# Attention scores of two key tiles made together in four row groups, with one wider shift per tile

**Trace summary.** The page is one execution under the profiler, slowest core; times in us unless marked ns, Lnnn a source line. Parts: engine busy times, 40 slices in busy tenths (PEclk is TensorE's granted clock), DMA queues, the critical chain, the costliest instruction groups (busy, mean ns, idle before and its releaser), DMA issues. The chain is left out here.

```text
span 1545.7 us, 34902 instructions
## 1 busy us (share of the span) xinstructions
PE 1385.5 (90%) x12768; PEld 1020.4 (66%) x12768; DVE 1244.9 (81%) x1686; ACT 1151.2 (74%) x2975; POOL 1104.1 (71%) x1093
## 2 busy tenths in 40 slices
PE   6999999999999999998877777777777899999995
PEld 5888888888888888876433333333333678888884
DVE  4888888888888888897879999999999644666664
ACT  5877777777777777773789999999999334555552
POOL 2987877778888887863569999999999452444441
PEclk9999999999999999999999999999999999999998
DMA  4224121111111111002755030020000016889884
GB/s 132 58 65 109 43 76 44 44 37 43 38 38 40 41 37 44 16 1 29 211 128 88 3 46 1 6 43 2 1 1 1 1 49 249 298 311 302 313 304 148
DMA packets 106868, 133.01 MB, mean 86 GB/s; under 512 B 43274, under 2 KB 97617, under 8 KB 103256
## 3 DMA queue, kind: packets, MB, share of 16 engines
q1 hardware_dynamic: 96872, 61.61, 16.6%
q0 software_dynamic: 9840, 69.36, 12.7%
HBM read 110.47 MB, written 14.49 MB: 81 GB/s over the span
## 5 line engine op out<-in xcount | busy, mean ns | idle before, releaser
L573 POOL TENSOR_TENSOR half<-prob 128x512 f32<-128x512 f32 (+1 forms) x208 | 263.7, 1268 | 124.7 <-ACT prob L614 122.5
L737 DVE TENSOR_REDUCE mx<-ps_s 128x16 fp32r<-128x1024 f32 (+1 forms) x208 | 254.3, 1223 | 90.9 <-PE ps_s L664 90.6
L608 ACT ACTIVATE prob<-ps_s,mx 128x64 f32<-128x64 f32 (+1 forms) x832 | 195.4, 332 | 148.6 <-issue 129.5
L1407 DVE TENSOR_TENSOR state<-ps_u,state 128x1024 f32<-128x1024 f32 x252 | 297.3, 1220 | 7.0 <-POOL state L1270 3.0
L1365 PE MATMUL ps_y<-state,cz 128*32 128x256 f32 x2048 | 247.3, 384 | 1.8 <-DVE zs L1387 1.0
L664 PE MATMUL ps_s<-qbd,kT 64*128 64x256 f32 (+1 forms) x1664 | 234.8, 401 | 0.2
L1365 PEld LDWEIGHTS ps_y<-state,cz 128*32 128x32 f32 x2048 | 108.9, 110 | 105.6 <-issue 29.1
L1347 PE MATMUL ps_u<-x_rows,b_diag 48*128 48x256 bf16 x1024 | 78.3, 272 | 108.6 <-DVE state L1407 105.3
L664 PEld LDWEIGHTS ps_s<-qbd,kT 64*128 64x128 f32 (+1 forms) x1664 | 139.9, 182 | 45.8 <-issue 21.2
L1286 ACT ACTIVATE ps_a<-A,dt 128x256 f32<-128x256 f32 x378 | 160.2, 465 | 10.3 <-DVE state L1403 10.2
L578 POOL TENSOR_TENSOR quarter<-half 128x256 f32<-128x256 f32 (+1 forms) x208 | 153.4, 738 | 16.3
(11 more groups left out here) (267 smaller groups left out, 3608.5 us busy)
## 6 DMA issues: line engine op xcount, KB each, us to landing
raw<-in_ctxT_dram SPq DMA_DIRECT2D x80, 268.0 KB, 2.8
x_rows<-ssm_x SPq DMA_DIRECT2D x96, 64.0 KB
raw<-in_ctxT_dram SPq DMA_DIRECT2D x16, 261.0 KB, 2.8
b_diag<-blank SPq DMA_DIRECT2D x2, 2048.0 KB, 9.0
slot_rows<-blank SPq DMA_DIRECT2D x1, 3483.0 KB, 16.9
xg<-slot_rows SPq DMA_DIRECT2D x27, 128.0 KB, 5.4
ssm_x<-xp SPq DMA_DIRECT2D x6, 384.0 KB, 4.1
back<-y_slots SPq DMA_DIRECT2D x8, 256.0 KB, 4.4
```

The costliest lines, as they stand in the source:

```text
L573: pool.tensor_tensor(half[0:rows, :, :], prob[0:rows, g % SLOTS, :, 0:L // 2], prob[0:rows, g % SLOTS, :, L // 2:L], ALU.add).then_inc(hal ...
L608: nc.scalar.activation(prob[0:rows, g % SLOTS, h, :], part[:, h, :], ACT.Exp, bias=minus_max[0:rows, g % 2, h:h + 1])
L737: nc.vector.tensor_reduce(mx[0:rows, g % 2, :], part, AX_X, ALU.max, negate=True)\
L1407: nc.vector.tensor_tensor(h, flat(ps_u[k % 2][:, :, :]), h, ALU.add).then_inc(state_ready, 1)
```

**Starting point.**

- runs: 1549.56 us median of 3 (1547.29 to 1550.11)
- profiled execution: 1547.42 us; its span, first to last instruction, 1545.7 us
- busy in that span: PE 1385.5 (90%), DVE 1244.9 (81%), ACT 1151.2 (74%), POOL 1104.1 (71%)
- mean granted TensorE clock: 0.990
- attention's score products: 31.9 to 703.5 us of the span

**Task.**

```python
q = (queries @ Wq + bq).reshape(N, L, H, D)     # N 16, L 64, H 16, D 16
k = (keys @ Wk + bk).reshape(N, S, H, D)        # S 1601
v = (values @ Wv + bv).reshape(N, S, H, D)
sm = jnp.einsum('nlhd,nshd->nlhs', q, k) / math.sqrt(D)
sm = jax.nn.softmax(sm, axis=1)
attn = jnp.einsum('nlhs,nshd->nlhd', sm, v).reshape(N, L, H * D)
return attn @ Wo + bo
```

**Modification.**

- Scores are made for both tiles of a pair in one call, after both tiles of the pair before were read. Each product now covers two heads: 32 contraction rows, 128 moving columns. The 16 products come in two turns of eight. Within a turn the even and the odd tile use different quarters of the array's rows, so four row groups write four different banks; the second turn swaps the quarters and waits on `scores_ready` for the first to end.
- The shift covers heads 8 to 15: 512 columns, the whole second bank. The four biased exponentials go; one exponential of 512 columns remains on the second bank (`exponential_shifted`), followed later by that of the subtracted half (`exponential_rest`).
- The order of every engine's work in a pair changes. VectorE takes both maxima, then both subtractions. ScalarE: bias, even shifted exponential, both job copies, odd shifted exponential, both plain exponentials, split of a chunk. TensorE: first job, even shift, second job, odd shift, values, scores of the next pair, outputs.

```diff
--- before.py
+++ after.py
@@ -41,8 +41,7 @@
 NK = KD * NCH
 RAW = 3
 SLOTS = 8
-SHIFTED = slice(8, 12)
-DIRECT = range(12, 16)
+SHIFTED = slice(8, 16)
 
 
 DI, NS, NH, HD = 512, 64, 8, 64
@@ -597,18 +596,17 @@
                     act.wait_ge(v_product, last_pair(n - 2, c) + 1)
                 raise_chunk(act, nc, a, n, c)
 
-            def exponential(g):
+            def exponential_shifted(g):
                 n, t, rows = tile(g)
-                act.wait_ge(max_ready, g + 1)
                 act.wait_ge(shifted, g + 1)
                 if g >= SLOTS:
                     act.wait_ge(pv_done, g - SLOTS + 1)
                 part = ps_s[g % 2][0:rows, :, :].rearrange("p c (h l) -> p (c h) l", h=HC)
-                for h in DIRECT:
-                    nc.scalar.activation(prob[0:rows, g % SLOTS, h, :], part[:, h, :], ACT.Exp,
-                                         bias=minus_max[0:rows, g % 2, h:h + 1])
                 nc.scalar.activation(prob[0:rows, g % SLOTS, SHIFTED, :], part[:, SHIFTED, :], ACT.Exp)\
                     .then_inc(direct_done, 1)
+
+            def exponential_rest(g):
+                n, t, rows = tile(g)
                 act.wait_ge(sub_ready, g + 1)
                 rest = prob[0:rows, g % SLOTS, 0:HC, :]
                 nc.scalar.activation(rest, rest, ACT.Exp).then_inc(exp_ready, 1)
@@ -624,17 +622,15 @@
             for i in range(PAIRS):
                 if i:
                     put_bias(i - 1)
-                exponential(2 * i)
+                exponential_shifted(2 * i)
+                for kind, n, j in jobs_of(i):
+                    job(m, kind, n, j)
+                    m += 1
+                exponential_shifted(2 * i + 1)
+                exponential_rest(2 * i)
+                exponential_rest(2 * i + 1)
                 for n, c in splits_of(i):
                     split(n, c)
-                first, second = halves(jobs_of(i))
-                for kind, n, j in first:
-                    job(m, kind, n, j)
-                    m += 1
-                exponential(2 * i + 1)
-                for kind, n, j in second:
-                    job(m, kind, n, j)
-                    m += 1
             put_bias(PAIRS - 1)
 
         @block.tensor
@@ -649,23 +645,34 @@
                 else:
                     query_product(nc, sb, a, ps_k[m % 2], n, j).then_inc(product, 1)
 
-            def scores(g):
-                n, t, rows = tile(g)
-                if t == 0:
-                    if n:
-                        pe.wait_ge(taken, jobs_until("k", n))
-                    pe.wait_ge(qbd_ready, (n + 1) * KD)
-                if g >= 2:
-                    pe.wait_ge(sub_ready, g - 1)
-                    pe.wait_ge(direct_done, g - 1)
-                for c in range(KD):
-                    for j in range(P // GR):
-                        group = slice(GR * j, GR * (j + 1))
-                        ins = nc.tensor.matmul(ps_s[g % 2][0:rows, j, c * HG * L:(c + 1) * HG * L],
-                                               kT[n % 2][group, c, t * P:t * P + rows],
-                                               qbd[n % 2][group, c, :, :].rearrange("p h l -> p (h l)"),
-                                               start=(c == 0), stop=True, skip_group_check=True)
-                ins.then_inc(scores_ready, 1)
+            def scores(p):
+                pair = (2 * p, 2 * p + 1)
+                for g in pair:
+                    n, t, rows = tile(g)
+                    if t == 0:
+                        if n:
+                            pe.wait_ge(taken, jobs_until("k", n))
+                        pe.wait_ge(qbd_ready, (n + 1) * KD)
+                if p:
+                    pe.wait_ge(sub_ready, 2 * p)
+                    pe.wait_ge(direct_done, 2 * p)
+                for turn in range(2):
+                    if turn:
+                        pe.wait_ge(scores_ready, 2 * p + 1)
+                    for c in range(KD):
+                        for g in pair:
+                            n, t, rows = tile(g)
+                            side = (turn + g) % 2
+                            for j in range(P // GR):
+                                r = 2 * j + side
+                                group = slice(HQ * DH * r, HQ * DH * (r + 1))
+                                cols = slice(c * HG * L + side * HQ * L, c * HG * L + (side + 1) * HQ * L)
+                                ins = nc.tensor.matmul(ps_s[g % 2][0:rows, j, cols],
+                                                       kT[n % 2][group, c, t * P:t * P + rows],
+                                                       qbd[n % 2][group, c, HQ * side:HQ * (side + 1), :]
+                                                       .rearrange("p h l -> p (h l)"),
+                                                       start=(c == 0 and turn == 0), stop=True, skip_group_check=True)
+                    ins.then_inc(scores_ready, 1)
 
             def shift(g):
 
@@ -705,42 +712,44 @@
                              a["wq"][:, :, :].rearrange("p c n -> p (c n)"), start=True, stop=True)
             m = 0
             scores(0)
-            scores(1)
             for i in range(PAIRS + 3):
                 first, second = halves(jobs_of(i))
-                if i < PAIRS:
-                    shift(2 * i)
                 for kind, n, j in first:
                     job(m, kind, n, j)
                     m += 1
-                if 1 <= i <= PAIRS:
-                    values(i - 1)
                 if i < PAIRS:
-                    shift(2 * i + 1)
-                if i + 1 < PAIRS:
-                    scores(2 * i + 2)
+                    shift(2 * i)
                 for kind, n, j in second:
                     job(m, kind, n, j)
                     m += 1
+                if i < PAIRS:
+                    shift(2 * i + 1)
+                if 1 <= i <= PAIRS:
+                    values(i - 1)
+                if i + 1 < PAIRS:
+                    scores(i + 1)
                 for g in outputs_of(i):
                     outputs(g)
-                if i + 1 < PAIRS:
-                    scores(2 * i + 3)
 
         @block.vector
         def _(dve):
-            def softmax_part(g):
-
-                n, t, rows = tile(g)
-                part = ps_s[g % 2][0:rows, :, :].rearrange("p c (h l) -> p (c h) l", h=HC)
-                dve.wait_ge(scores_ready, g + 1)
-                nc.vector.tensor_reduce(mx[0:rows, g % 2, :], part, AX_X, ALU.max, negate=True)\
+            def heads_of(g):
+                return ps_s[g % 2][0:tile(g)[2], :, :].rearrange("p c (h l) -> p (c h) l", h=HC)
+
+            def maximum(g):
+
+                rows = tile(g)[2]
+                dve.wait_ge(scores_ready, 2 * (g // 2) + 2)
+                nc.vector.tensor_reduce(mx[0:rows, g % 2, :], heads_of(g), AX_X, ALU.max, negate=True)\
                     .then_inc(max_ready, 1)
+
+            def subtract(g):
+
+                rows = tile(g)[2]
                 dve.wait_ge(max_ready, g + 1)
                 if g >= SLOTS:
                     dve.wait_ge(pv_done, g - SLOTS + 1)
-
-                nc.vector.tensor_tensor(prob[0:rows, g % SLOTS, 0:HC, :], part[:, 0:HC, :],
+                nc.vector.tensor_tensor(prob[0:rows, g % SLOTS, 0:HC, :], heads_of(g)[:, 0:HC, :],
                                         minus_max[0:rows, g % 2, 0:HC].unsqueeze(2).broadcast_to([rows, HC, L]), ALU.add)\
                     .then_inc(sub_ready, 1)
 
@@ -782,11 +791,12 @@
 
             for i in range(PAIRS + 4):
                 if i < PAIRS:
-                    softmax_part(2 * i)
+                    maximum(2 * i)
+                    maximum(2 * i + 1)
+                    subtract(2 * i)
+                    subtract(2 * i + 1)
                 for n in ends(i):
                     take_output(n)
-                if i < PAIRS:
-                    softmax_part(2 * i + 1)
                 if 1 <= i <= PAIRS:
                     scale_values(i - 1)
```

**Forecast.** TensorE's own queue was taken to bound attention: -69 us for full pairs, +3 bare pairs, +6 qbd, +6 early pairs gave -54 us, from 1547.4 to 1493.4 profiled, so 1496 us forecast; range 1484 to 1540.

**Outcome.** The edit saved 2.5% of the run time.

The change takes 1510.95 us (median of 4 runs, 1509.71 to 1512.85) against 1549.55 us before (median of 4): ratio 0.9754, 95% interval 0.9739 to 0.9769. That is 38.6 us faster; the forecast was 1496 us, in a range of 1484 to 1540. The profiled execution took 1509.71 us, its span is 1508.0 us; the profiled executions lie 37.7 us apart.

The account below looks back on a forecast made before the run.

Parts of the forecast that it names:

- scores of a pair: TensorE's score products in two turns, with a wait between: 1.37 us per pair in place of 2.14.
- two wider shifts: TensorE's two shifts per pair at twice the columns: 0.11 us more each, +0.22.
- full-array stretch: TensorE's key products, value products and shifts of a pair merged into one stretch: 3.52 us.
- outputs: TensorE's output products in a full pair: 1.01 us, as in the profile before.
- full pair: A pair with two key jobs on TensorE: 5.90 us, 0.74 less, in 93 pairs, -69 us.
- (a): Pairs without jobs: the second shift waits for VectorE, 5.70 us instead of 5.43, 11 times, +3 us.
- (b): GpSimd's qbd of the next batch falls behind an even tile, 14 times, +6 us.
- the ring: Loop through GpSimd's sums to VectorE's scale_values: 11.9 against 11.8 us for two pairs, expected just not to bind.
- (c): Pairs 1 to 5: the chunk split in the pair just before is ready late, 5 x 1.2, +6 us.
- rival 2: Scores: only two of four row groups work at once, 0.88 us more per pair, 1588 us; chance 0.07.
- Rival 1: Loop through GpSimd or wait between turns (0.33 us) binds, or ScalarE's copies lie end to end: 1525 or 1538; chance 0.16.
- Rival 3: Scores: TensorE's weight loads queue one behind another, 2.6 us more per pair, 1766 us; chance 0.03.

Follow-up runs that it names:

- e6: Kernel before with only the wider shift over the whole second bank, and without the four biased exponentials: 1566.42 us, 1.0109 times before.
- e5: The change with GpSimd's next-batch qbd and, from pair 6 on, chunk low parts moved behind the odd tile's quarter-sum: 1509.61 us, 0.9728 times before.
- e1: The change with the old score products (64 rows, 256 columns) for both tiles in one stretch without a turn: 1553.44 us, 1.0027 times before.
- e2: The change with one more wait of TensorE on its own result, in the second turn of the scores: 1547.25 us, 0.9985 times before.
- e8: e7 plus e3's early split for batch 1, and GpSimd's qbd and chunk work behind the odd tile's quarter-sum: 1483.48 us, 0.9556 times before.
- e9: e3 with batch 1's split moved behind the two shifted exponentials, ahead of the plain ones: 1503.93 us, 0.9705 times before.
- e7: The change with each row group writing its own bank for both tiles, no turn, shifts and shifted exponentials reordered: 1516.01 us, 0.9767 times before.
- e3: The change with batch 1's chunks split at the start of a pair and low parts made ahead of the even tile's sums: 1506.33 us, 0.9716 times before.

**Why the prediction held, and where the sum was off.**

| term | forecast | measured |
|---|---|---|
| scores of a pair | 1.37 | 1.47 |
| two wider shifts | +0.22 | +0.21 (e6) |
| full-array stretch | 3.52 | 3.53 |
| outputs | 1.01 | 1.01 |
| full pair | 5.90 | 6.01 |
| (a) bare pair | 5.70 | 5.85 |
| (b) `qbd` in the ring | +6 us | nothing that moving it gives back (e5) |
| (c) first pairs | +6 us | +5.7 us (43.2 - 37.5) |
| sum in attention | -54 us | -40.8 us |

- **What bounds it** was right: e1, e2, e6 and e8 each changed TensorE's own work in a pair by a known amount (+0.46, +0.37 and, with its shifts, -0.30 by the timelines of e1, e2 and e8; +0.22 by forecast in e6), and the mean pair followed by +0.46, +0.37, -0.29 and +0.21.
- **Scores.** Four row groups do work at once; rival 2 is refuted by 1.47 in place of 2.25. The mis-sized step is the price of the turn, 0.06 for the end of its products and 0.05 for the start behind the wait: 0.11 on top of a stretch of 0.63, where the first turn's 0.82 leaves 0.19. The stretch's own price of 0.19 for load and drain is 0.22 in e8 (1.10 less 8 x 0.11). 0.10 too little per pair is 0.10 x 104 = 10 of the missing 13 us. It also accounts for most of (a): 5.70 and 0.10 is 5.80. The other terms that were off partly cancel: (b)'s 6 us were not lost, while the first six pairs gave 4 less (below), the pairs that e5 moved 0.29 x 7 = 2 less, and one bare pair lost 1.4 (last section). Rival 1's dearer wait, 0.06 and 0.33, would have made the scores 1.65 us; they took 1.47.
- **Loads.** Rival 3 is refuted: 16 loads, which one after another at 0.11 would take 1.76 us, took 0.54.
- **The start.** (c) was right in cause and size. Wrong was that these pairs also gain 0.74 each: even in e9 the first six take 37.5 us, as before the change. That is 6 x 0.74 = 4 us. By e9's trace the fourth and fifth of them do gain, 0.6 each, the first three lose 1.1 together, and the sixth stays at 8.0 us (7.97 before): there VectorE's `z` waits 2.7 us for GpSimd, which makes two low parts, 2.44 us, between the sums of a pair. In e8, where that work stands behind the sums, the sixth takes 5.70. No run moved it alone.
- **The ring** (rival 1) was right to be watched and did not bind: VectorE's waits for GpSimd turned into waits for the scores when they were taken away (e5). e7 shows the same ring binding. (b) was wrong: VectorE's wait for it is not on the path there, since moving it away gave nothing back.
- **The turn's reason.** By the Trainium skill, "TensorEngine Tiling (Array Packing)", section "Gotcha 1: PSUM Pressure", different row tiles may not access the same PSUM bank at once, and software has to keep them apart. The change does that with a wait at 0.37 us, the four-bank layout with an arrangement in which the case never comes up. No run here shows what an overlap in one bank would do.

**What to carry to other kernels.**

Where small products fill only part of the array's rows, giving each row group a bank of its own lets loads and products of all groups run together (here 1.10 us in e8, where two groups took 1.93 in e1); prefer a layout that needs no wait between them, since a wait of TensorE on its own result costs the drain and a new start (0.37 us here). Before shortening the bounding engine, list the loops that are hidden behind it with their length: e7 gained nothing until GpSimd's order was changed with it. An order that suits the steady state should be checked in the first few iterations, where data is made one step ahead of use.

**What had not been expected of the hardware.**

The same 32 products of the output projection ran at different granted clocks in different executions. The code just ahead of them doesn't decide it alone: the change, e3 and e9 are the same from the seventh pair on, and the clock is 1.00 in the change and e9, but not in e3. The windows of the change, of e8 and of e3 that hold these products:

```profile
675.00:684.00 9.00, 8.13 (x35) 6.55 (x36) 6.83 (x19) 0.00 (x0) 0.00 (x0) 1.00 0.01 3
```

```profile
644.00:653.00 9.00, 8.85 (x32) 7.17 (x32) 5.67 (x16) 0.00 (x0) 0.00 (x0) 0.80 0.00 0
```

```profile
671.00:681.00 10.00, 9.41 (x31) 7.84 (x32) 5.76 (x16) 0.00 (x0) 0.00 (x0) 0.69 0.01 2
```

The granted clock is 1.00, 0.80 and 0.69, that is, partly at the lower of the two levels, 1.2 and 2.4 GHz, in e8 and e3. In the 13 us ahead of them TensorE had been busy 8.51 us in the change (clock 1.00), 7.82 in e8 (0.87) and 8.88 in e3 (0.98). From the start of the projection to VectorE's first sum into `state` (L1403 before) the kernel before takes 73.6 us, the change 73.7, e3 76.6, e8 78.9, e7 80.5. So 3 to 7 us went into a slower passage behind attention, of which the projection's clock is one visible part: in e9 and e5 the 32 products take 7.15 us (7.14 before), and the passage still 75.5 and 76.9. What decides it there is open.

The clock also fell near the end of the change's attention. One of its bare pairs takes 7.37 us, those beside it 5.85; the granted clock is 0.5 from 646 to 649 us, and in the 6 us ahead TensorE had been busy 4.49 at 1.00. e9 has the same instructions there, and TensorE busy the same 4.49 of the 6 us ahead; its clock stays at 1.00 and that pair takes 5.98. So 1.4 us of the time differ between these two executions without a change in the code there.
